# A transformer block on eight cores: merged loads, W1's threshold summed part by part, and later loads held until W1 has landed

### What does this kernel compute?

```python
# _L0_xattn_ref: layernorm(x)'s later rows and ctx make a new memory; the oldest rows are
# compressed by a strided convolution (conv_w, conv_b, rate 4)
def _quantize(W):
    gamma = jnp.mean(jnp.abs(W))
    return jnp.clip(jnp.round(W / (gamma + EPS)), -1.0, 1.0)

Wq1 = _quantize(W1)                      # W1: 2048 x 512
Wq2 = _quantize(W2)                      # W2: 512 x 2048
h = jax.nn.relu(jnp.einsum('bsd,fd->bsf', x, Wq1) + b1)
out = jnp.einsum('bsf,df->bsd', h, Wq2) + b2

x = x + _L0_xattn_ref(ctx_1024, _layernorm(x), conv_w, conv_b, 1024, 1024, 4)
x = x + _L0_ffn_ref(_layernorm(x), W1, b1, W2, b2)
```

### What was edited?

- The constants (now 32 columns wide) come in one transfer with the first memory rows. x, memory, W1, W2 and conv_w lie in the chip's memory so that each transfer reads one contiguous block; each output tile is contiguous too.
- SyncE waits for all ten parts of W1 before it issues the windows, W2, the conv bias and everything after.
- VectorE takes the sums of W1's parts 6 and 8 (one chunk each), ScalarE the other eight. ScalarE's root for the first layer norm stands after two sums, not three.
- TensorE multiplies the sums by a matrix that holds the threshold's factor and adds the epsilon term first, so that PSUM holds the threshold; the quantising reads it there, and the VectorE step that made it is gone.
- The warm-up of 28, 14 and 6 matmuls becomes 6 per row tile and 6 more after the root, 3 after each transposed tile, and 30 spread between the ten products.

```diff
-WARM_UP = (28, 14, 6)
+THR_UNIT = 0.5 / (NF * D)
+DVE_PARTS = ((6, 8), (3, 4))
+WARM_ROWS = 6
+WARM_TURN = 3
+W1_SUM_ORDER = (0, 1, 2, 3, 4, 5, 6, 7, 8, 9)
+W1_SUM_WARM = (0, 0, 0, 8, 8, 6, 3, 3, 2, 0)
...
-            load_rows(xs, memory, xs_loaded, 0)
-            sp.dma_start(consts[:, :], consts_in).then_inc(consts_loaded, DMA)
-            load_rows(x1, x, x_loaded, 0)
+            sp.dma_start(consts_xs[:, 0:C_ALL + TH * D], memory_first).then_inc(xs_loaded[0], DMA)
+            load_memory(0, 1)
+            for j in range(HALVES):
+                load_x(0, j)
             for j, (f, n) in enumerate(zip(W1_FIRST, W1_PARTS)):
-                sp.dma_start(w1_raw[:, f:f + n, :], w1[:, f:f + n, :, :].rearrange("p c k m -> p c (k m)")).then_inc(
-                    w1_loaded[j], DMA)
+                load_weights(w1_raw, w1, f, n, w1_loaded[j])
+            for j in range(len(W1_PARTS)):
+                sp.wait_ge(w1_loaded[j], DMA)
             sp.dma_start(conv_rows[:, :], windows).then_inc(windows_loaded, DMA)
...
             root(0, 0, T, T)
-            for j in range(3):
+            for j in range(2):
                 abs_sum_w1(j)
             root(1, 0, T, 2 * T)
-            for j in range(3, 5):
+            for j in range(2, 4):
                 abs_sum_w1(j)
             for t in range(T):
                 first_parts(0, t, ph[t])
-            for j in range(5, len(W1_PARTS)):
-                abs_sum_w1(j)
+            for j in range(4, len(W1_PARTS)):
+                if j not in DVE_PARTS[0]:
+                    abs_sum_w1(j)
...
+            for j in DVE_PARTS[0]:
+                abs_sum_w1(j)
...
-            threshold(0)
+            dve.wait_ge(total_ready, 1)
...
-                return nc.vector.scalar_tensor_tensor(w1_q[:, c, part], sizes[:, part], thr[:, 0, 0:1],
+                return nc.vector.scalar_tensor_tensor(w1_q[:, c, part], sizes[:, part], po[0][:, 0:1],
...
-            pe.wait_ge(ones_made, 1)
+            pe.wait_ge(ones_made, 3)
             pe.wait_ge(ident_made, 1)
-
-            pe.wait_ge(x1_made, 2)
-            warm_up(WARM_UP[0])
+            nc.tensor.matmul(po[0][:, 0:1], thr_units[:, :], eps_part[:, :], start=True, stop=False)
+
+            for t in range(T):
+                pe.wait_ge(x1_made, t + 1)
+                warm_up(WARM_ROWS)
+            pe.wait_ge(std_ready, 2)
+            warm_up(WARM_ROWS)
             for t in range(T):
                 turn(0, t, ph[t])
-            warm_up(WARM_UP[1])
-            w1_total()
-            warm_up(WARM_UP[2])
+                warm_up(WARM_TURN)
+            for j, count in zip(W1_SUM_ORDER, W1_SUM_WARM):
+                w1_threshold(j)
+                warm_up(count)
```

More of the change, by code:

```diff
@@ L41 @@
 W1_PARTS = (2, 2, 2, 2, 2, 2, 1, 1, 1, 1)
+THR_UNIT = 0.5 / (NF * D)
 W2_PARTS = (4, 4, 4, 2, 2)
-W2_DVE_PARTS = (3, 4)
+DVE_PARTS = ((6, 8), (3, 4))
 MM1_BANKS = 4
@@ L56 @@
 C_B1 = 5
-C_ALL = C_B1 + CF
+C_ALL = 32
 def firsts(parts):
@@ L74, in given @@
         return nc.dram_tensor(name, shape, F32, kind="ExternalInput").ap()
-    x = given("x_rows", (2, P, T, D))
-    memory = given("memory_rows", (2, P, T, D))
+    x = given("x_rows", (2, HALVES, P, TH * D))
+    memory_first = given("memory_first_rows", (P, C_ALL + TH * D))
+    memory = given("memory_rows", (2 * HALVES - 1, P, TH * D))
     windows = given("window_rows", (P, D))
[L79 to L82, removed]
+    w1 = given("w1", (P * CF * D,))
+    w2 = given("w2", (P * CF * D,))
+    conv_w = given("conv_w", (CD, P, RATE * D))
     conv_b = given("conv_b", (1, D))
     b2 = given("b2", (1, D))
-    out = nc.dram_tensor("out_rows", (2, P, T, D), F32, kind="ExternalOutput").ap()
+    out = nc.dram_tensor("out_rows", (2, T, P, D), F32, kind="ExternalOutput").ap()
     with ExitStack() as stack:
@@ L99, in xattn_ffn_program @@
         x1 = sb("x1", [P, 2, T, D], F32)
-        xs = sb("xs", [P, 2, T, D], F32)
+        consts_xs = sb("consts_xs", [P, C_ALL + 2 * T * D], F32)
+        consts = consts_xs[:, 0:C_ALL]
+        xs = consts_xs[:, C_ALL:].rearrange("p (g t d) -> p g t d", g=2, t=T)
         xt_hi = sb("xt_hi", [P, CD, G], F16)
@@ L116, in xattn_ffn_program @@
         b2_all = sb("b2_all", [P, D], F32)
-        consts = sb("consts_sb", [P, C_ALL], F32)
         b1_s = sb("b1_s", [P, CF], F32)
@@ L121, in xattn_ffn_program @@
         ones = sb("ones", [P, P], F32)
+        thr_units = sb("thr_units", [P, P], F32)
         eps = sb("eps", [P, 1], F32)
         wsum = sb("wsum", [P, 2, len(W1_PARTS)], F32)
+        eps_part = sb("eps_part", [P, 1], F32)
         w2_abs = sb("w2_abs", [P, 1], F32)
@@ L151, in z_bank @@
             return ph[(c + 2 * g) % MM1_BANKS]
-        consts_loaded = sem("consts_loaded")
         xs_loaded = [sem(f"xs_loaded{j}") for j in range(2 * HALVES)]
@@ L168, in xattn_ffn_program @@
         abs_summed = [sem("w1_abs_summed"), sem("w2_abs_summed")]
-        w2_dve_abs_summed = sem("w2_dve_abs_summed")
+        dve_abs_summed = [sem("w1_dve_abs_summed"), sem("w2_dve_abs_summed")]
         w1_signs_made = sem("w1_signs_made")
@@ L209, in _, with load_memory, load_x @@
         def _(sp):
[L210 to L213, removed]
-            load_rows(xs, memory, xs_loaded, 0)
-            sp.dma_start(consts[:, :], consts_in).then_inc(consts_loaded, DMA)
-            load_rows(x1, x, x_loaded, 0)
+            def load_memory(g, j):
+                n = g * HALVES + j
+                first = C_ALL + n * TH * D
+                sp.dma_start(consts_xs[:, first:first + TH * D], memory[n - 1]).then_inc(xs_loaded[n], DMA)
+            def load_x(g, j):
+                sp.dma_start(x1[:, g, j * TH:(j + 1) * TH, :].rearrange("p t d -> p (t d)"), x[g, j]).then_inc(
+                    x_loaded[g * HALVES + j], DMA)
+            def load_weights(raw, src, first, count, loaded):
+                sp.dma_start(raw[:, first:first + count, :].rearrange("p c d -> p (c d)"),
+                             src[first * P * D:(first + count) * P * D].rearrange("(p f) -> p f", p=P)).then_inc(
+                    loaded, DMA)
+            sp.dma_start(consts_xs[:, 0:C_ALL + TH * D], memory_first).then_inc(xs_loaded[0], DMA)
+            load_memory(0, 1)
+            for j in range(HALVES):
+                load_x(0, j)
             for j, (f, n) in enumerate(zip(W1_FIRST, W1_PARTS)):
-                sp.dma_start(w1_raw[:, f:f + n, :], w1[:, f:f + n, :, :].rearrange("p c k m -> p c (k m)")).then_inc(
-                    w1_loaded[j], DMA)
+                load_weights(w1_raw, w1, f, n, w1_loaded[j])
+            for j in range(len(W1_PARTS)):
+                sp.wait_ge(w1_loaded[j], DMA)
             sp.dma_start(conv_rows[:, :], windows).then_inc(windows_loaded, DMA)
             for j, (f, n) in enumerate(zip(W2_FIRST, W2_PARTS)):
-                sp.dma_start(w2_raw[:, f:f + n, :], w2[:, f:f + n, :]).then_inc(w2_loaded[j], DMA)
+                load_weights(w2_raw, w2, f, n, w2_loaded[j])
             sp.dma_start(conv_bias[COMP_AT:P, :], conv_b.to_broadcast([STRIP, D])).then_inc(conv_bias_loaded, DMA)
@@ L227, in _ @@
             sp.dma_start(b2_sum[0:1, :], b2).then_inc(b2_loaded, DMA)
-            load_rows(xs, memory, xs_loaded, 1)
-            load_rows(x1, x, x_loaded, 1)
+            for j in range(HALVES):
+                load_memory(1, j)
+            for j in range(HALVES):
+                load_x(1, j)
             for k in range(CD):
                 sp.wait_ge(w1_quant, (k + 1) * RATE)
-                sp.dma_start(conv_wt[:, k * RATE:(k + 1) * RATE, :], conv_w[:, k * RATE:(k + 1) * RATE, :]).then_inc(
+                sp.dma_start(conv_wt[:, k * RATE:(k + 1) * RATE, :].rearrange("p r d -> p (r d)"), conv_w[k]).then_inc(
                     conv_w_loaded[k], DMA)
@@ L237, in _ @@
                 sp.wait_ge(x1_biased, T + t + 1)
-                sp.dma_start(out[0, :, t, :], x1[:, 0, t, :]).then_inc(out_stored, DMA)
+                sp.dma_start(out[0, t], x1[:, 0, t, :]).then_inc(out_stored, DMA)
             for t in range(T - 1):
                 sp.wait_ge(out_ready, T + t + 1)
-                sp.dma_start(out[1, :, t, :], x1[:, 1, t, :]).then_inc(out_stored, DMA)
+                sp.dma_start(out[1, t], x1[:, 1, t, :]).then_inc(out_stored, DMA)
             for j, cols in enumerate(last_cols):
                 sp.wait_ge(out_ready, 2 * T + j)
-                sp.dma_start(out[1, :, T - 1, cols], x1[:, 1, T - 1, cols]).then_inc(out_stored, DMA)
+                sp.dma_start(out[1, T - 1, :, cols], x1[:, 1, T - 1, cols]).then_inc(out_stored, DMA)
             sp.wait_ge(out_stored, (2 * T + 1) * DMA)
@@ L251, in _ @@
             nc.gpsimd.memset(ones[:, :], 1.0).then_inc(ones_made, 1)
+            nc.gpsimd.memset(thr_units[:, :], THR_UNIT).then_inc(ones_made, 1)
+            nc.gpsimd.memset(eps_part[:, :], 0.5 * EPS / (P * THR_UNIT)).then_inc(ones_made, 1)
             nc.gpsimd.memset(ident[:, :], 0.0).then_inc(pool_seq, 1)
```

(49 more changed lines are left out.)

### Where does the old version spend its time?

The page is one execution under the profiler, slowest core; times in us unless marked ns, Lnnn a source line. Parts: engine busy times, 40 slices in busy tenths (PEclk is TensorE's granted clock), DMA queues, the critical chain, the costliest instruction groups (busy, mean ns, idle before and its releaser), DMA issues.

```text
span 155.8 us, 1900 instructions; the slowest of 8 cores (150.9 to 155.8 us)
## 1 busy us (share of the span) xinstructions
PE 135.5 (87%) x690; PEld 68.2 (44%) x690; DVE 103.1 (66%) x205; ACT 86.9 (56%) x146; POOL 43.0 (28%) x33
## 2 busy tenths in 40 slices
PE   0005669999999999898999999999999999999993
PEld 0004457734444454133444455444444444444582
DVE  0369597387669996589899957787788767520110
ACT  3001788328997788997790797777677730000000
POOL 3001999999990000000000000000000000499000
PEclk9999965969988999999999999999999999999999
DMA  4999999999997536200000000000000000003931
GB/s 152 149 244 365 330 318 373 328 306 288 399 331 259 168 124 181 93 0 0 0 0 4 0 0 0 0 2 4 0 0 0 0 0 0 4 0 146 218 107 67
DMA packets 5530, 19.32 MB, mean 124 GB/s; under 512 B 753, under 2 KB 1009, under 8 KB 4626
## 3 DMA queue, kind: packets, MB, share of 16 engines
q1 hardware_dynamic: 5522, 19.22, 39.5%
HBM read 17.12 MB, written 2.10 MB: 123 GB/s over the span
## 4 chain that ended last, share of the span: by engine, by line
PE 62%; DVE 12%; DMA 12%; ACT 7%; SPq 4%; issue 1%; DVEq 0%
PE ph L690 21%; PE po L716 13%; PE ph L703 8%; PE po L703 8%; DMA w_raw<-w 7%; DMA w_raw<-conv_w 5%; DVE w_q L467 3%; PE po L784 3%; SPq L219 3%; DVE h_parts L479 2%; ACT w_q L297 2%; PE ph L666 2%; ACT h_parts L336 2%; ACT h L340 2%; PE ps L661 2%; PE ps L784 2%
## 5 line engine op out<-in xcount | busy, mean ns | idle before, releaser
L690 PE MATMUL ph<-xt_hi,w_q 128*128 128x512 f16 x128 | 50.6, 395 | 0.2 <-DVE w_q L467 0.2
L690 PE MATMUL ph<-xt_lo,w_q 128*128 128x512 f16 x128 | 50.6, 395 | 0.0
L262 POOL TENSOR_SCALAR w_q<-w_raw 128x512 f16<-128x512 f32 x16 | 31.8, 2017 | 12.9 <-DMA w_raw<-w 12.9
L268 POOL TENSOR_TENSOR x<-x,b_all 128x512 f32<-128x512 f32 x8 | 9.8, 1269 | 87.7 <-DVE b_all L630 87.7
L479 DVE TENSOR_TENSOR h_parts<-h,h_parts 128x512 f16<-128x512 f32 x32 | 21.9, 691 | 14.2 <-ACT h L340 14.2
L336 ACT ACTIVATE h_parts<-ph,b_s 128x512 f16<-128x512 f32 x32 | 22.2, 695 | 13.9 <-PE ph L690 13.9
L340 ACT ACTIVATE h<-ph,b_s 128x512 f32<-128x512 f32 x32 | 22.2, 694 | 0.0
L716 PE MATMUL po<-w_q,h_parts 128*128 128x512 f16 x96 | 21.1, 379 | 0.0
L661 PE MATMUL ps<-ident 128*128 128x256 f16 x48 | 8.7, 358 | 13.4 <-DVE x L433 13.4
L690 PEld LDWEIGHTS ph<-xt_hi,w_q 128*128 128x128 f16 x128 | 13.0, 102 | 16.6 <-issue 4.3
L690 PEld LDWEIGHTS ph<-xt_lo,w_q 128*128 128x128 f16 x128 | 12.9, 101 | 15.9 <-issue 3.7
(11 more groups left out here) (69 smaller groups left out, 123.1 us busy)
## 6 DMA issues: line engine op xcount, KB each, us to landing
w_raw<-w SPq DMA_DIRECT2D x8, 512.0 KB, 12.0
w_raw<-conv_w SPq DMA_DIRECT2D x4, 1024.0 KB, 8.9
w_raw<-w SPq DMA_DIRECT2D x3, 1024.0 KB, 18.2
xs<-memory_rows SPq DMA_DIRECT2D x4, 512.0 KB, 13.6
x<-x_rows SPq DMA_DIRECT2D x4, 512.0 KB, 16.2
out_rows<-x SPq DMA_DIRECT2D x7, 256.0 KB, 3.8
w_raw<-w SPq DMA_DIRECT2D x4, 256.0 KB, 13.5
conv_rows<-window_rows SPq DMA_DIRECT2D x1, 256.0 KB, 14.8
```

Source lines behind the costliest of these rows:

```text
L262: nc.gpsimd.tensor_scalar(w1_q[:, c, :], w1_raw[:, c, :], 0.0, SIGN_SIZE, ALU.is_ge, ALU.subtract).then_inc(w1_signs_made, 1)
L690: last = nc.tensor.matmul(z_bank(g, c)[:, :], w1_q[:, c, k * P:(k + 1) * P], part[:, k, :], start=(k == 0 and part is xt_hi), stop=(k == C ...
```

### How long did it take before?

| what | us |
|---|---|
| median of 3 runs | 156.5 (156.1 to 156.87) |
| the profiled execution, own time | 157.62 |
| its slowest core (core 2), first to last instruction | 155.8 |
| spans of cores 0 to 3 | 155.1, 151.4, 155.8, 154.7 |
| spans of cores 4 to 7 | 154.2, 150.9, 154.6, 152.6 |
| core 2: TensorE / VectorE / ScalarE busy | 135.5 / 103.1 / 86.9 |
| mean granted TensorE clock, cores 0 to 3 | 0.956, 0.978, 0.956, 0.955 |
| mean granted TensorE clock, cores 4 to 7 | 0.989, 1.000, 0.978, 0.978 |

### What happened to the run time?

Run time went down by 0.74%.

| | before | after |
|---|---|---|
| median, us (20 runs each) | 156.62 | 155.88 |
| ratio of the times | | 0.9926 (95%: 0.9901 to 0.9951) |
| profiled execution, own time, us | 157.62 | 156.64 |
| its slowest core's span, us | 155.8 (core 2) | 154.8 (core 3) |
| spans of all cores, us | 150.9 to 155.8 | 149.9 to 154.8 |

The change made the kernel 0.7% faster, by 0.7 us (the medians) to 1.2 us (the ratio), where 3.3 us had been forecast. Each kernel has one profiled execution, and both of these are longer than the median of their kernel, by 1.0 us before and 0.8 us after; times read from them carry that error.

What follows compares the result with a forecast made beforehand. TensorE was taken to bound most of the kernel; 156.5 us less 2.2 for layer 1's earlier start and 1.1 for the clock gave 153.2 us, range 150.7 to 156.4 us.

Steps and rivals of the forecast that it cites:

- The other two terms: Layer 1's earlier start, 2.2 us, and the better clock TensorE gets, 1.1 us; together the whole forecast gain.
- The earlier start of layer 1: Layer 1 of the first rows no longer waits as long for ScalarE's sums of W1; start gains 2.2 us.
- two sums moved from ScalarE to VectorE: Two of four short W1 sums go to VectorE, idle 2.9 us there; ScalarE's last sum ends 1.6 us sooner.
- the threshold made by TensorE out of products taken one by one: Before layer 1: 0.2 us saved for the removed VectorE step and about 0.4 us of matrix steps.
- A short sum: One of ScalarE's four short sums of W1, counted at 0.8 us each with its read-out.
- the root placed earlier: ScalarE's root one sum earlier frees up to 1.2 us for the transposes, hidden behind the sums, so not added.
- The clock: TensorE's clock was 0.66 of full at 30 to 35 us, costing 1.7 us; spread warm-up should recover 1.1 us.
- Holding the loads back should add nothing: Making the loads behind W1 wait was given no gain or cost in the sum.
- W1 goes ahead of the held loads anyway: Reason for pricing the held loads at nothing: W1 is transferred before them even without the wait.
- W2 is first read near 37 us: Second reason for pricing the held loads at nothing: W2 is not read until near 37 us.
- The pause: Gap of some 2 us in the transfers, opened by holding the loads back.
- the last part of conv_w stays tied to the quantising: Conv_w's last part, 7.2 us alone before, could take back some of an earlier finish; no size given.

### Why the forecast gain of 3.3 us came out as about 1

The main cause is the wait that holds back all loads behind W1. It cost 2.5 us: with nothing changed but that wait removed, the changed kernel took 152.9 us, 0.9767 of the kernel before, where with it the ratio was 0.9926. The other two terms together came out near their forecast of 3.3 us, as the kernel gives 0.0233 of 156.5, or 3.6 us, without the wait; the larger of them did so partly by luck.

- The earlier start of layer 1 was put at 2.2 us: 1.6 us from two sums moved from ScalarE to VectorE, 0.6 us from the threshold made by TensorE out of products taken one by one. The size was near: the mean of the eight cores went from 29.8 to 27.1 us, 2.7 us (1.7 us against the old kernel with only the hold added, which started layer 1 at 28.8). The parts were off, both ways. A short sum had been counted at 0.8 us of ScalarE, but the read-out of one overlaps the next sum, and they start 0.61 us apart, so two save 1.2 us. ScalarE of the kernel before, core 2:

```profile
14.95 1.06 ACT L292 ACTIVATE h_parts<-w_raw 128x1024 f32<-128x1024 f32 x1 [5.14 <-DMA w_raw<-w]
...
27.50 0.62 ACT L292 ACTIVATE h_parts<-w_raw 128x512 f32<-128x512 f32 x1
...
28.11 0.62 ACT L292 ACTIVATE h_parts<-w_raw 128x512 f32<-128x512 f32 x1
```

- In the same term, ScalarE's last sum of W1 started not 1.6 but 3.1 us sooner (means of the cores: 24.4 against 27.5 us). The sums from the first to the last took 1.4 us less, which the two moved sums nearly explain, and the first one started 1.7 us sooner (12.8 against 14.4 us), because W1's first part had landed sooner. The prediction had no term for that. From the last sum's start to layer 1 the time did not shrink by 0.6 us; it grew from 2.3 to 2.7 us. With the warm-up of before, none of it between the products, it was 2.1 us: the warm-up matmuls between the products cost about what taking them one by one was to save. That the root placed earlier gives nothing of its own was argued and not tried.
- The clock was put at 1.1 us. Right within what can be measured: in the changed kernel every core had a granted clock of 1.00 from 20 to 50 us, where the slowest core before had 0.53 to 0.85 in five of the six 5 us stretches. With the old warm-up put back (and no hold) the ratio rose from 0.9767 to 0.9827, 0.9 us, with intervals that overlap. The clock of the first 5 us of layer 1 fell to 0.50 on the slowest core then, after 4.3 us in which TensorE had only small products with gaps of 0.2 us; with warm-up matmuls between the products it was 1.00 on all cores. The Trainium skill, "TensorE: Matmul & The Clock Gate", section "Why this matters for your kernels", advises to leave no long idle gap between bursts of matmuls. The traces agree in the direction, but the longest gap of that core from 13.7 us to the fall was 1.3 us, so it was not one long gap that the spread warm-up closed.
- The step that failed: "Holding the loads back should add nothing". It cost 2.5 us. Two reasons had been given. That W1 goes ahead of the held loads anyway was right: layer 1 started at 26.9 us without the hold and at 27.1 with it. The Trainium skill, "DMA: Bandwidth & Descriptors", section "Queues, rings and completion order", says that each transfer engine takes its descriptors in ring order; the start times agree. That W2 is first read near 37 us was a time of the kernel before: with the faster head ScalarE came to W2 at 32.8 us on the slowest core and waited 1.3 us for it (two more cores waited 0.4 and 0.5 us). Most of the damage, though, was at the far end of the same queue, at conv_w.
- The pause had been put at 2 us. Measured by what was not moved between 20 and 30 us it was 2.1 us on core 0, as forecast, but 5.7 us on the slowest core: 213 and 75 GB/s in the ten microseconds around W1's landing, against 324 and 347 without the hold. The queue had had slack before (0.59 and 0.19 busy from 50 to 60 us); with the hold it was full until 62 us.
- The remark that the last part of conv_w stays tied to the quantising and could take back some of an earlier finish named the right spot, and the sum gave it no price. Two shifts met there: TensorE came to conv_w 4.1 us earlier (55.9 instead of 60.0 us, mean of the cores) while the loads came later. All eight cores waited, up to 3.0 us. The fourth quarter took 6.7 to 8.4 us from its issue, against 5.5 to 6.2 us without the hold. On the slowest core it was also issued late, 27.8 us after layer 1's start instead of 26.1 to 26.2 without the hold: the wait for W2 held up ScalarE, behind it the quantising of W1, and layer 1 took 30.2 us instead of 28.5. With the fourth quarter of conv_w not loaded at all, the changed kernel took 152.8 us; without the hold the same omission gave only 0.6 us. And in the kernel before, whose TensorE comes late, the hold alone gave a ratio of 1.003 (0.9994 to 1.0071): a clear cost appears only once the head is faster.
- A second loss was not foreseen: at the convolution the clock fell again on four cores. On the slowest core, after two idle stretches of 1.4 us with eight matmuls between them, eight matmuls took 1.94 us instead of 1.06 and the next four 1.73 instead of 1.03, 1.6 us together. The clock from 60 to 70 us was 0.66 to 0.83 on four cores with the hold, after waits of 2.6 to 3.0 us in all; core 7 waited 2.9 us and kept 1.00. Without the hold every core's mean over the whole span was 0.999 or 1.000 in the profiled execution.

What stays open: what made W1's first part land sooner. The contiguous layout of the inputs or the merged loads at the start would fit, but no run separated them; the hold is not the cause, as the first sum starts at 12.8 us in the changed kernel without it too. It is also open how the hold's 2.5 us divide between conv_w's late landing and the wait for W2: with the hold and without the fourth quarter 0.9 us was left to the same kernel without the hold, inside the intervals.

### What carries over to other kernels?

A wait put in front of a queue of loads is paid by the load at the queue's end, not by the first one it holds; look up who reads the last transfers, and how much slack the engines show there, before calling it free. When two parts of a change meet at one point (compute earlier, data later), price that point for both shifts together: neither part shows the cost alone. If loads must be held, let them go while a few microseconds of transfers are still queued: waiting for six of ten parts cost nothing that could be measured. And when a term comes out near its forecast, check its parts: two errors can cancel in it, as they did in the earlier start here.

### What did the runs show of the hardware?

Emptying the queue cost the cores very different amounts. With the hold, SyncE issued the first held load between 23.1 and 24.6 us on the eight cores. The four that were first (23.1 to 23.9 us) moved 296 to 366 GB/s from 25 to 30 us, the four behind them (24.0 to 24.6 us) only 75 to 184 GB/s. Here are the windows of core 0, whose held loads went out at 23.2 us, and of core 3 (24.4 us); the last number is the rate in GB/s:

```profile
20.00:25.00 5.00, 5.00 (x50) 4.50 (x48) 4.47 (x11) 4.34 (x11) 5.00 (x4) 1.00 0.65 206
25.00:30.00 5.00, 4.33 (x26) 2.25 (x25) 4.32 (x7) 1.30 (x3) 5.00 (x3) 1.00 0.93 323
...
20.00:25.00 5.00, 5.00 (x50) 4.72 (x49) 5.00 (x12) 4.50 (x9) 5.00 (x3) 1.00 0.65 213
25.00:30.00 5.00, 4.33 (x35) 3.04 (x34) 3.46 (x8) 1.04 (x5) 5.00 (x4) 1.00 0.29 75
```

Between these two, a little over a microsecond's delay went with a rate four times lower in the next five; the other three late cores moved about half of what the early ones did. The order of restart does not settle it: in the changed kernel without conv_w's fourth quarter, whose loads are the same up to there, a core that restarted at 23.2 us moved 189 GB/s and one that restarted at 23.7 us moved 326.

The cores' numbers show a pattern. In all three kernels with the full hold, each of the pairs 0 and 1, 2 and 3, 4 and 5, 6 and 7 had one faster and one slower core from 25 to 30 us, and each pair together moved 441 to 580 GB/s; in the changed kernel without the hold each pair moved 680 to 700 GB/s, shared almost equally. That the two cores of a pair contend for the memory when they restart would fit, but it was not tried.

A quarter of conv_w (1 MB) took 7.2 us from issue to use on the slowest core before, 8.1 us on the slowest core after, and 5.5 to 6.2 us in the changed kernel without the hold (on the five cores that wait for it). On the slowest core after, the matmuls on the third and on the fourth quarter started 2.4 us apart (61.39 and 63.81 us). The Trainium skill, "DMA: Bandwidth & Descriptors", section "Anatomy of one DMA — SWDGE (gpsimd) path", gives a fixed cost of about 2 us, besides the time of the data, for a transfer issued by GpSimd. All transfers here are issued by SyncE, so no run here shows that cost.
